# Decoder block on one core: transposed x and its two matrices as 16-bit halves, two buffers of x instead of three

### Which function is being tuned?

```python
# 1. gated linear recurrence, then layer norm
Bu_proj = einsum('bls,ds->bld', einsum('bld,sd->bls', x, B_w), C_w)
h       = exclusive_scan(sigmoid(log_decay), Bu_proj)
gate    = sigmoid(einsum('bld,ed->ble', x, gate_w) + gate_b)
x1      = layernorm(x + gate * h)
# 2. bidirectional cross attention with ctx_1024, W_qv: 1024x256, then layer norm
x2      = layernorm(x1 + xattn(x1, ctx_1024, w_sim, b_sim, W_qv, b_qv))
# 3. 8 routed experts (top 2) and one shared expert, hidden width 512, then layer norm
out     = layernorm(x2 + moe(x2) + shared(x2))
```

### Which lines change?

The transposed x is split into an upper and a lower 16-bit half: ScalarE writes the upper (a cast), GpSimd the lower (x minus the upper). The two matrices are split once at the start, scaled by 256. Each single-precision product of 128x256 becomes three 16-bit ones. The halves `xT16` have one buffer. x has two buffers instead of three, which makes room for them, and its loads are issued one step later.

```diff
-        x_sb = a.ring(3, W2)
+        x_sb = a.ring(2, W2)
+        xT16 = a.take(W2).bitcast(F16).rearrange("p (a n) -> p a n", a=2)
...
-        gm = a.take(DC * 512).rearrange("p (c n) -> p c n", c=DC)
+        gm = a.take(DC * 512).bitcast(F16).rearrange("p (a c n) -> p a c n", a=2, c=DC)
...
 @block.sync
                 if real(i) and real(i + 2):
-                    sp.wait_ge(gate_mm, i + 1)
+                    sp.wait_ge(xTlo_s, i + 1)
                     load_xT(i + 2)
...
-                if i >= 0 and real(i + 3):
+                if i >= 0 and real(i + 2):
                     sp.wait_ge(addx_s, i + 1)
-                    load_x(i + 3)
+                    load_x(i + 2)
...
 @block.gpsimd
                 if real(e):
                     scatter(e, 1)
+                if real(i + 1):
+                    pool.wait_ge(xThi_s, i + 2)
+                    g.tensor_tensor(xT16[:, 1, :], xT_sb[(i + 1) % 2], xT16[:, 0, :], ALU.subtract).then_inc(xTlo_s, 1)
                 if real(c):
                     norm_pool(pool, mv2, mv2_s, nrm2, ve2_s, rs2_s, mr2_s, nb2_s, x2_s, c)
...
 @block.scalar
+            s_.activation(gm[:, 0, :, 0:D], gw_raw, ACT.Copy, scale=WSCALE).then_inc(gm_s, 1)
...
-                    s_.copy(gm[:, k, D:2 * D], gm_ps[k]).then_inc(gm_s, 1)
+                    s_.activation(gm[:, 0, k, D:2 * D], gm_ps[k], ACT.Copy, scale=WSCALE).then_inc(gm_s, 1)
...
-                    s_.activation(two(th), gate_ps, ACT.Tanh, scale=0.5).then_inc(th_s, 1)
+                    s_.activation(two(th), gate_ps, ACT.Tanh, scale=0.5 / WSCALE).then_inc(th_s, 1)
+                if real(i + 1):
+                    act.wait_ge(xT_in[(i + 1) % 2], 16 * turn(i + 1, 2) + 16)
+                    wait(act, gate_mm, i + 1)
+                    s_.copy(xT16[:, 0, :], xT_sb[(i + 1) % 2]).then_inc(xThi_s, 1)
...
 @block.vector
+            dve.wait_ge(gm_s, 1)
+            v.scalar_tensor_tensor(out=gm[:, 1, :, 0:D], in0=gw_raw, scalar=WSCALE, in1=gm[:, 0, :, 0:D],
+                                   op0=ALU.mult, op1=ALU.subtract).then_inc(gmlo_s, 1)
+            for k in range(DC):
+                dve.wait_ge(gm_s, k + 2)
+                v.scalar_tensor_tensor(out=gm[:, 1, k, D:2 * D], in0=gm_ps[k], scalar=WSCALE, in1=gm[:, 0, k, D:2 * D],
+                                       op0=ALU.mult, op1=ALU.subtract).then_inc(gmlo_s, 1)
...
 @block.tensor
                 if real(a):
-                    pe.wait_ge(xT_in[a % 2], 16 * turn(a, 2) + 16)
+                    pe.wait_ge(xTlo_s, a + 1)
...
-                            last = mm(bp_ps[:, s, :], part(xT_sb[a % 2], ch, s), gm[:, ch, D:2 * D], start=ch == 0, stop=ch == DC - 1)
+                            for k, (pa, pw) in enumerate(PARTS):
+                                last = mm(bp_ps[:, s, :], part(xT16[:, pa, :], ch, s), gm[:, pw, ch, D:2 * D],
+                                          start=ch == 0 and k == 0, stop=ch == DC - 1 and k == 2)
...
-                            last = mm(gate_ps[:, s, :], part(xT_sb[a % 2], ch, s), gm[:, ch, 0:D],
-                                      start=a == 0 and ch == 0, stop=a > 0 and s == 1 and ch == DC - 1)
+                            for k, (pa, pw) in enumerate(PARTS):
+                                last = mm(gate_ps[:, s, :], part(xT16[:, pa, :], ch, s), gm[:, pw, ch, 0:D],
+                                          start=a == 0 and ch == 0 and k == 0, stop=a > 0 and s == 1 and ch == DC - 1 and k == 2)
```

More of the change, by code:

```diff
@@ L122, in build @@
         ones_b = sb("ones_b", [P, P], BF16)
+        scales_b = sb("scales_b", [3, P], BF16)
         iota8 = sb("iota8", [P, E])
@@ L176, in build @@
         dest = sb("dest", [P, TU, 2], U32)
-        AREA = 22750
+        AREA = 22686
         area = sb("area", [P, AREA])
         a = Arena(area, 0, AREA)
-        x_sb = a.ring(3, W2)
+        x_sb = a.ring(2, W2)
+        xT16 = a.take(W2).bitcast(F16).rearrange("p (a n) -> p a n", a=2)
         c_sb = a.ring(4, W2)
@@ L212, in build @@
         bias_part = [wx[0:1, 0, k, :].bitcast(BF16) for k in range(2)] + [wx[0:1, 1, 0, :].bitcast(BF16)]
+        gw_raw = x2T[0].bitcast(F32).rearrange("p (c n) -> p c n", c=DC)
         Bw_sb = x1[0][0:S, 0:D]
@@ L239, in build @@
         k1_in, k2_in = sems("k1_in k2_in")
-        x_in = [sem(f"x_in{i}") for i in range(3)]
+        x_in = [sem(f"x_in{i}") for i in range(2)]
         c_in = [sem(f"c_in{i}") for i in range(4)]
@@ L254, in build @@
         out_done = [sem(f"out_done{i}") for i in range(2)]
-        pool_k, exp_s, rw_s, bias_in_s, part_s, rest_s, dk_s, set_mm, apow_s, gm_s, wplus_s, pad_s = sems(
-            "pool_k exp_s rw_s bias_in_s part_s rest_s dk_s set_mm apow_s gm_s wplus_s pad_s")
+        pool_k, exp_s, gmlo_s, xThi_s, xTlo_s, rw_s, bias_in_s, part_s, rest_s, dk_s, set_mm, apow_s, gm_s, wplus_s, pad_s = sems(
+            "pool_k exp_s gmlo_s xThi_s xTlo_s rw_s bias_in_s part_s rest_s dk_s set_mm apow_s gm_s wplus_s pad_s")
         whi_s, wlo_s = sems("whi_s wlo_s")
@@ L283, in build @@
         K1 = [(decay[:, 0, :], log_decay), (bias_in[:, 0:D], gate_b), (bias_in[:, D:2 * D], b_qv), (ident[:, :], c_ident),
-              (Bw_sb, Bw), (CwT_sb, CwT), (gm[:, :, 0:D], gwT.rearrange("(c p) n -> p c n", p=P))]
+              (Bw_sb, Bw), (CwT_sb, CwT), (gw_raw, gwT.rearrange("(c p) n -> p c n", p=P))]
         K2 = [(tri[:, :], c_tri), (wsim_sb[:, :, :], w_sim), (bsim_sb[:, :], b_sim.partition_broadcast(P)),
@@ L349, in load_x @@
             def load_x(p):
-                load(x_sb[p % 3], x, p).then_inc(x_in[p % 3], 16)
+                load(x_sb[p % 2], x, p).then_inc(x_in[p % 2], 16)
             def load_c(p):
@@ L374, in _ @@
             load_c(1)
-            load_x(2)
             load_c(2)
@@ L493, in _ @@
             g.memset(ones_b[:, :], 1.0).then_inc(pool_k, 1)
+            g.memset(scales_b[:, :], WSCALE).then_inc(pool_k, 1)
             g.memset(eps[:, :], EPS).then_inc(pool_k, 1)
@@ L497, in _ @@
             g.memset(padrow[:, :, 0:D], 0.0).then_inc(pad_s, 1)
-            pool.wait_ge(pool_k, 4)
+            pool.wait_ge(pool_k, 5)
             for k in range(2):
@@ L517, in _ @@
                     pool.wait_ge(gated_s, a + 1)
-                    pool.wait_ge(x_in[a % 3], 16 * turn(a, 3) + 16)
+                    pool.wait_ge(x_in[a % 2], 16 * turn(a, 2) + 16)
                     wait(pool, x1_s, a)
-                    g.tensor_tensor(x1pre, th, x_sb[a % 3], ALU.add).then_inc(addx_s, 1)
+                    g.tensor_tensor(x1pre, th, x_sb[a % 2], ALU.add).then_inc(addx_s, 1)
                     norm_pool(pool, mv1, mv1_s, nrm1, ve1_s, rs1_s, mr1_s, nb1_s, x1_s, a)
@@ L748, in _ @@
             dve.wait_ge(set_mm, 3)
-            v.tensor_scalar(apow, apow_ps, 0.5, None, ALU.mult).then_inc(apow_s, 1)
+            v.tensor_scalar(apow, apow_ps, 0.5 / WSCALE, None, ALU.mult).then_inc(apow_s, 1)
             def constants():
@@ L1022, in _ @@
                 mm(gm_ps[ch], Bw_sb[:, ch * P:(ch + 1) * P], CwT_sb, start=True, stop=True).then_inc(set_mm, 1)
-            pe.wait_ge(gm_s, 2)
+            pe.wait_ge(gmlo_s, 1 + DC)
             def pair_tr(dst, src):
@@ L1037, in bias @@
                 def bias(dst, which):
-                    mm(two(dst), ones_b[0:3, :], bias_b[:, which, :].unsqueeze(1).to_broadcast([3, 2, D]), start=True, stop=False)
+                    mm(two(dst), (scales_b if which == 0 else ones_b)[0:3, :], bias_b[:, which, :].unsqueeze(1).to_broadcast([3, 2, D]), start=True, stop=False)
                 def qv(s):
@@ L1063, in _ @@
                         last.then_inc(set_mm, 1)
-                        pe.wait_ge(pool_k, 4)
+                        pe.wait_ge(pool_k, 5)
                         pe.wait_ge(bias_in_s, 48)
@@ L1068, in _ @@
                         for ch in range(DC):
-                            last = mm(gate_ps[:, s, :], part(xT_sb[a % 2], ch, s), gm[:, ch, 0:D],
-                                      start=a == 0 and ch == 0, stop=a > 0 and s == 1 and ch == DC - 1)
+                            for k, (pa, pw) in enumerate(PARTS):
+                                last = mm(gate_ps[:, s, :], part(xT16[:, pa, :], ch, s), gm[:, pw, ch, 0:D],
+                                          start=a == 0 and ch == 0 and k == 0, stop=a > 0 and s == 1 and ch == DC - 1 and k == 2)
                         if a == 0:
-                            last = mm(gate_ps[:, s, :], ones_b[0:3, :], bias_b[:, 0, :], start=False, stop=True)
+                            last = mm(gate_ps[:, s, :], scales_b[:, :], bias_b[:, 0, :], start=False, stop=True)
                     last.then_inc(gate_mm, 1)
```

### What does the profiler show before the change?

One profiled execution on the slowest core, in us unless ns is written; L12 is line 12 of the kernel. 1 busy time (PEld: TensorE's weight loads), 2 busy tenths in 40 slices (PEclk: granted clock), 3 DMA queues, 4 the chain that ended last, 5 costly groups with the idle time before them and its releaser, 6 DMA issues.

```text
span 1404.8 us, 32775 instructions
## 1 busy us (share of the span) xinstructions
PE 1326.8 (94%) x10495; PEld 1121.4 (80%) x10496; DVE 884.3 (63%) x2231; ACT 617.9 (44%) x1108; POOL 563.7 (40%) x827
## 2 busy tenths in 40 slices
PE   4999999999999977799999999999999998999995
PEld 2688888888888866588888888888888887888874
DVE  3678888888887655345545445454454547777786
ACT  2566656656666533233333333333333334444443
POOL 1235666666666645022232232222322234444443
PEclk9999999999999988899999999999999999999998
DMA  6345665655544313233222222222222316655542
GB/s 192 112 143 160 199 200 181 193 176 166 187 145 136 106 68 137 69 71 74 64 68 65 65 67 64 65 68 65 67 65 65 85 60 206 190 167 180 182 143 68
DMA packets 201024, 167.98 MB, mean 120 GB/s; under 512 B 113954, under 2 KB 160804, under 8 KB 200932
## 3 DMA queue, kind: packets, MB, share of 16 engines
q1 hardware_dynamic: 178036, 122.80, 31.6%
q0 software_dynamic: 12960, 35.54, 7.3%
q10 hardware_dynamic: 9936, 8.46, 1.8%
HBM read 83.18 MB, written 64.91 MB: 105 GB/s over the span
## 4 chain that ended last, share of the span: by engine, by line
PE 52%; POOL 21%; issue 16%; DVE 6%; ACT 2%; DMA 1%; SPq 1%; ACTq 0%; POOLq 0%; DVEq 0%
PE ps L1166 31%; PE ps L1229 13%; POOL expert_rows L506 8%; POOL nrm L484 3%; POOL area L520 2%; PE ps L1190 2%; POOL area L528 2%; POOL nrm L486 1%; DVE area L929 1%; POOL nrm L488 1%; DVE area L989 1%; POOL nrm L481 1%; PE ps L1057 1%; DVE area L977 1%; PE ps L1069 1%
## 5 line engine op out<-in xcount | busy, mean ns | idle before, releaser
L1166 PE MATMUL ps<-area,wall 128*128 128x256 f16 x4944 | 564.3, 274 | 20.0 <-DMA area<-x_cols 9.0
L1166 PEld LDWEIGHTS ps<-area,wall 128*128 (+1 forms) x4944 | 482.1, 98 | 87.8 <-issue 20.1
L968 DVE SCALAR_TENSOR_TENSOR area<-area,ps 128x1024 f32<-128x1024 f32 x71 | 86.7, 1221 | 196.3 <-ACT area L693 187.9
L1229 PE MATMUL ps<-wall,area 128*128 x1704 | 197.7, 273 | 2.8 <-issue 2.7
L1229 PEld LDWEIGHTS ps<-wall,area 128*128 128x128 f16 x1704 | 165.4, 98 | 26.2 <-issue 7.2
L543 POOL DMA_INDIRECT expert_out<-area,dest x142 | 138.8, 978 | 81.7 <-POOL dest L538 50.0
L685 ACT CAST area<-area 128x1024 f16<-128x1024 f32 x71 | 74.2, 1045 | 207.5 <-DVE area L962 207.5
L538 POOL TENSOR_TENSOR dest<-second,area 128x2 uint32<-128x2 uint32 x71 | 14.0, 198 | 369.8 <-ACT area L689 333.3
L506 POOL DMA_INDIRECT expert_rows<-area,posr x128 | 128.4, 1003 | 32.6 <-issue 32.6
L965 DVE TENSOR_TENSOR area<-area 128x1024 f16<-128x1024 f32 x71 | 87.0, 1226 | 80.1 <-ACT area L685 80.1
L693 ACT ACTIVATE area<-ps 128x1024 f32<-128x1024 f32 x71 | 72.7, 1024 | 140.9 <-PE ps L1166 140.9
(11 more groups left out here) (155 smaller groups left out, 2019.1 us busy)
## 6 DMA issues: line engine op xcount, KB each, us to landing
area<-expert_out SPq DMA_DIRECT2D x64, 256.0 KB, 3.9
area<-in_wunits SPq DMA_DIRECT2D x54, 256.0 KB, 3.1
area<-in_xT SPq DMA_DIRECT2D x32, 256.0 KB
area<-in_x SPq DMA_DIRECT2D x32, 256.0 KB, 2.9
area<-in_cT SPq DMA_DIRECT2D x32, 256.0 KB, 3.5
area<-in_ctxt SPq DMA_DIRECT2D x32, 256.0 KB, 3.0
x_rows<-area SPq DMA_DIRECT2D x32, 256.0 KB
x_cols<-area SPq DMA_DIRECT2D x32, 256.0 KB, 3.8
```

Of the source, the lines that this page charges most:

```text
L968: v.scalar_tensor_tensor(out=tthg, in0=tthg, scalar=1.0, in1=g_ps, op0=ALU.add, op1=ALU.mult).then_inc(thg_s, 1)
L1166: last = mm(acc_ps[:, hch * TR:(hch + 1) * TR], wunit(e, w * DC + ch, pw, hch * P, (hch + 1) * P), xT[:, at:at + TR], start=ch == 0 and k ...
L1229: last = mm(ty_ps[:, h, :], thT[c.slot(2)][:, pa, at:at + P], wdown(ec, hch, pw), start=hch == 0 and k == 0, stop=hch == HC - 1 and k == 2)
```

### How long did it take before?

| | before |
|---|---|
| time, median of 3 runs | 1406.93 us (1406.37 to 1410.29) |
| the profiled execution's own time | 1407.08 us |
| its span | 1404.8 us |
| granted TensorE clock, mean | 0.981 |
| busy: PE / DVE / ACT / POOL | 1326.8 / 884.3 / 617.9 / 563.7 us (94 / 63 / 44 / 40%) |

### Faster or slower?

| | before | after |
|---|---|---|
| time, median of 4 runs each | 1407.2 us (1406.37 to 1410.29) | 1429.45 us (1426.5 to 1431.1) |
| the profiled execution's span | 1404.8 us | 1426.5 us |
| granted TensorE clock, mean | 0.981 | 0.971 |
| busy: PE / DVE / ACT / POOL | 1326.8 / 884.3 / 617.9 / 563.7 us | 1321.2 / 912.1 / 635.6 / 603.7 us |

A forecast was written before the change was run, and what follows sets the result against it. TensorE was taken to set the 14.9 us step, the loop becoming the bound at 15.9 us after the change; +20 us in full steps, -8 in first and last, +1 or 2 at the start gave 1420 us, range 1395 to 1438.

The forecast's parts named there:

- The direction and the mechanism: First stage: cast (0.6 us) and subtraction (1.0 to 1.2) stand in the loop; full steps about 1.0 us longer, kernel slower.
- TensorE sets the step, and the loop is 14.2 us: First stage before the change: TensorE's gapless matmuls set the 14.9 us step; the loop through the other engines takes 14.2.
- The sum of 13 us: Whole kernel: full steps +20 us, first and last steps -8, splitting the matrices +1 or 2; about +13 us.
- The 21 full steps: First-stage steps with both scatters and weight halves: about 1.0 us longer each, +20 us in all.
- The last steps: The 5 last first-stage steps, without weight halves: TensorE sets the step, 0.7 us saved each.
- The start: Splitting the matrices at the start of the kernel: adds 1 or 2 us.
- The first six steps: The 6 first steps of the first stage, without scatters: TensorE sets the step, 0.7 us saved each.
- The buffers of x change nothing: Loads of x in the first stage: no effect from the buffer change, since a load has a step or more.
- The rival: First stage: added operations fill loop slack, 32 steps save 0.7 us each, 1384 us; chance of faster by over 0.3%: 0.2.

### Why was the prediction right, and which of its steps were not?

The main cause of the measured loss: the work of splitting x in every step lies in a serial loop through ScalarE, VectorE and GpSimd, and in the steps with full work that loop was already as long as TensorE's own list, so faster products could not shorten these steps and the added work made them longer. With the cast and the subtraction left out of the steps the changed kernel took 1399.5 us, with only the subtraction left out 1406.9, with both in place 1429.45: adding the cast costs 7.4 us and the subtraction on top of it about 22, while the products alone are worth 7 against the kernel before (1406.2 beside those runs).

- *The direction and the mechanism* held. The forecast was that both operations stand in the loop and lengthen a full step from 14.9 to 15.9 us; the steps from 9 to 25 went from 15.00 to 16.23. The durations of the added operations were right: 0.6 and 1.2 us. That the step came so near is partly luck, as two errors offset: the loop was taken as 14.2 us where the step without the two operations is 15.13, and their whole 1.7 us was added where they lengthened the step by 1.1.
- *"TensorE sets the step, and the loop is 14.2 us"* failed. With the split operations left out, and twelve 16-bit products taking 1.32 us where four single-precision ones took 1.73, a full step still took 15.13 us, and TensorE, busy 398 of 400 us before, was busy 384: the saving became waits for ScalarE. In that kernel a chain from one tanh to the next, through VectorE's weight halves, statistics and router work, TensorE's transposes and ScalarE's copies, takes 15.0 us without a product of the change. The step was misread in two ways. The 14.2 us were the shorter of two alternating intervals, 14.2 and 15.8, and an interval between two ends does not tell how much of it is waiting; and an engine without gaps was taken for the one that alone sets the pace, though the loop beside it was as long as its in-order list. The Trainium skill says in "Perfetto Trace Analysis", section "Identifying the Most-Contended Engine", that matmul busy time is a poor measure of TensorE's headroom and that weight-load busy time is a good one. In this trace weight loads were busy 322 of those 400 us before, 81%; whether the rest was headroom no run here shows, as the other loop held the steps.
- *The sum of 13 us* came out at 22, because three of its terms were mis-sized. The 21 full steps cost 26.3 us, not 20. The last steps, without weight halves, were forecast to gain 0.7 us each; the four from step 27 to 31 lost 0.9 together. Their 15.5 and 14.9 us in turn are GpSimd's own list of four scatters, two norms, two older additions and the new subtraction, with waits only for what follows from its own results (1.15 us for statistics, 1.78 for a cast); that is read from the timeline and not tested. The start, forecast to lose 1 or 2 us, gained 3.0: the gate's products of the first pair, with their bias, took 4.7 us before and 2.2 after. The first six steps, which have no scatters, gained 3.6 more, 0.6 a step where 0.7 was forecast.
- *"The buffers of x change nothing"* held: with two buffers alone the kernel before took 1406.93 us, ratio 0.9997.
- *The rival*, that the added operations fill slack and the time is 1384 us, is refuted: about 0.6 us of the two operations' 1.7 found room in a full step, the rest made it longer. The lowest time of any variant was the 1399.5 us without them.

The subtraction acts on more than GpSimd. Where it stands VectorE's product of x1 and the attended context takes longer (0.69 us before, 1.41 on average from 240 to 400 us after). Moved into the time in which GpSimd waits for VectorE's statistics it made the kernel slower, 1438.8 us: VectorE's weight halves then took 3.4 us for 2.5 in one pair looked at, 1751 ns for 1314 each on average, and the statistics come behind them. With only the cast moved the kernel took 1420.5 us, with both moved 1413.6: places differ by up to 25 us, but none makes the splitting free.

What stays open: how the loss of 16.23 us steps divides between GpSimd's own list and the longer path through VectorE and TensorE was read from timelines only. In the two kernels with the subtraction moved TensorE's granted clock was lower, 0.93 and 0.95 from 200 to 400 us for 0.97 in the changed kernel; its share in their steps was not separated. A kernel that makes the lower half elsewhere, on VectorE or ahead of the launch, was not tried.

### What carries over to other kernels?

An engine that is always busy does not set the pace alone if a loop beside it is as long; before a faster product is priced, follow that loop from result to result over at least two steps, keep its work apart from its waits, and ask which wait the saving will turn into. Preparation that a cheaper product needs is priced in the loop where it will stand, on engines that are idle over a third of the time as well (here ScalarE and GpSimd, busy 254 and 250 of 400 us). A wait of GpSimd for VectorE is not a free place for GpSimd work that keeps VectorE from finishing what is waited for.

### What did the runs show of the hardware?

In these kernels VectorE instructions with two inputs from SBUF (where the kernel's tiles lie) took longer beside GpSimd's 128x512 operations. A lower weight half took 671 ns at best and 2093 at worst in the changed kernel; the product of two SBUF tiles at line 893 took 2.03 us beside the subtraction, 691 to 2222 ns from 240 to 400 us, and 691 to 694 before (min/median/max in ns, after and before):

```profile
L893 DVE TENSOR_TENSOR area<-area x10: 691/1362/2222, 245.6 to 394.0; 128x512 f32<-128x512 f32 x10
...
L873 DVE TENSOR_TENSOR area<-area x11: 691/692/694, 242.2 to 392.1; 128x512 f32<-128x512 f32 x11
```

The statistics, which have one input, were not held up in the kernel with both operations moved:

```profile
253.40 1.63 POOL L526 TENSOR_TENSOR area<-area 128x512 f16<-128x512 f32 x1
...
253.94 0.74 DVE L794 BATCH_NORM_STATS2 bn<-area 128x6 f32<-128x256 f32 x2
```

They take 0.74 us there as elsewhere. The Trainium skill states this rule in "SBUF — State Buffer", section "Who interferes with whom": a VectorE instruction with two SBUF inputs contends with a GpSimd instruction that reads SBUF, one with a single input (outside the two-port modes) does not. The traces agree, by the numbers above.

TensorE's clock fell in some of the kernels in which it had gaps. Before, 1.00 was granted from 100 to 500 us, with TensorE busy 398 of these 400; after, 0.98, busy 375. In the kernel with only the products the clock was 1.00 from 250 to 252 us, in which TensorE waited 0.73 us, 0.81 from 252 to 254, and 0.50, the lower of its two levels, from 254 to 256. The twelve 16-bit products of one set took 2.77 us there, for 1.47 in the step before:

```profile
237.48 1.47 PE L1078 MATMUL ps<-area 128*128 128x256 f16 x12
...
251.08 0.71 PE L1152 MATMUL ps<-erow,area 2*128 2x128 f32 x4 [0.73 <-ACT area L630]
...
253.29 2.77 PE L1078 MATMUL ps<-area 128*128 128x256 f16 x12
```

Gaps were not always followed by a fall: with the subtraction left out TensorE was busy only 189 of the 200 us from 200 to 400, and 1.00 was granted on average. Nor is the clock what holds the steps at 15.1 us: from 300 to 400 us the kernel with only the products was granted 1.00 throughout, and its steps were as long.
